# Moving four pieces of work in a two-layer attention kernel: first weight split, one maximum tile, Pool's bias issue, the last sums

**Profiler page.** How to read it: one execution, slowest core, us unless ns; L and a number is a source line. 1 busy time by engine, 2 the same in 40 slices (tenths; PEclk the granted TensorE clock), 3 DMA queues, 4 the chain that set the end, 5 groups by cost and what they waited for, 6 DMA issues and landing times.

```text
span 793.8 us, 9822 instructions; the slowest of 8 cores (783.8 to 793.8 us)
## 1 busy us (share of the span) xinstructions
PE 751.8 (95%) x3770; PEld 518.7 (65%) x3770; DVE 509.1 (64%) x485; ACT 313.7 (40%) x373; POOL 245.9 (31%) x183
## 2 busy tenths in 40 slices
PE   2899999999899999998998999999999999999898
PEld 1688888998454555444544588688899964544456
DVE  4966733036688888887885964875310667888693
ACT  1522523112355555555554620524221045555540
POOL 0212112200455445543444330141211033544530
PEclk9999999999999999999999999999999999999999
DMA  8198589379756666676657742187763697887652
GB/s 241 41 246 270 157 279 308 119 213 214 225 116 174 185 176 194 142 210 121 205 89 197 187 164 78 57 210 221 217 236 124 181 288 237 218 245 152 188 114 79
DMA packets 65822, 145.22 MB, mean 183 GB/s; under 512 B 11344, under 2 KB 31952, under 8 KB 63824
## 3 DMA queue, kind: packets, MB, share of 16 engines
q1 hardware_dynamic: 57584, 135.38, 56.3%
q0 software_dynamic: 3904, 6.97, 5.0%
q10 hardware_dynamic: 4288, 2.25, 4.3%
HBM read 105.47 MB, written 35.13 MB: 177 GB/s over the span
## 4 chain that ended last, share of the span: by engine, by line
PE 71%; DVE 9%; DMA 9%; issue 6%; POOL 2%; ACT 2%; POOLq 0%; SPq 0%; ACTq 0%; DVEq 0%
PE ps L648 14%; PE ps L650 14%; PE ps L649 14%; PE ps L681 7%; PE ps L713 7%; PE ps L700 6%; PE ps L703 5%; DMA R<-r_scratch 4%; DVE nmax L1119 4%; DMA R<-q_scratch 3%; DVE accs L1135 2%; PE ps L796 2%; DMA attn<-in_x 1%; POOL accs L1360 1%; ACT R_float L955 1%
## 5 line engine op out<-in xcount | busy, mean ns | idle before, releaser
L1119 DVE TENSOR_REDUCE nmax<-ps 128x1 f32<-128x1024 f32 x144 | 174.8, 1214 | 130.4 <-PE ps L681 130.4
L648 PE MATMUL ps<-R 128*128 128x512 f32 (+1 forms) x648 | 222.3, 343 | 2.5 <-DVE R L1238 2.4
L650 PE MATMUL ps<-R 128*128 128x512 f32 (+1 forms) x648 | 221.5, 342 | 0.0
L649 PE MATMUL ps<-R 128*128 128x512 f32 (+1 forms) x648 | 221.3, 342 | 0.0
L955 ACT ACTIVATE R_float<-ps 128x1024 f32<-128x1024 f32 x144 | 142.5, 1023 | 151.8 <-PE ps L703 151.7
L713 PE MATMUL ps<-R_float,images 128*64 128x512 f32 x576 | 139.3, 605 | 1.3 <-ACT spare L939 1.3
L648 PEld LDWEIGHTS ps<-R 128*128 128x128 f32 x648 | 122.5, 189 | 23.9 <-issue 5.8
L649 PEld LDWEIGHTS ps<-R 128*128 128x128 f32 x648 | 122.5, 189 | 15.0
L650 PEld LDWEIGHTS ps<-R 128*128 128x128 f32 x648 | 122.6, 189 | 14.1
L1371 POOL TENSOR_TENSOR R<-wraw,R 128x1536 fp32r<-128x1536 f32 x17 | 61.9, 3644 | 205.5 <-ACT R L939 186.7
L681 PE MATMUL ps<-Kmax,R 128*128 128x512 f32 x288 | 99.6, 427 | 7.0 <-DVE nmax L1119 4.9
(11 more groups left out here) (65 smaller groups left out, 579.8 us busy)
## 6 DMA issues: line engine op xcount, KB each, us to landing
wraw<-in_wqkv SPq DMA_DIRECT2D x18, 768.0 KB, 8.0
R<-r_scratch SPq DMA_DIRECT2D x54, 256.0 KB, 4.9
k_scratch<-R SPq DMA_DIRECT2D x12, 1024.0 KB, 6.0
R<-k_scratch SPq DMA_DIRECT2D x24, 512.0 KB, 8.2
R<-q_scratch SPq DMA_DIRECT2D x18, 512.0 KB, 7.2
R<-q_scratch SPq DMA_DIRECT2D x32, 256.0 KB, 6.3
q_scratch<-R SPq DMA_DIRECT2D x12, 512.0 KB, 10.7
r_scratch<-R SPq DMA_DIRECT2D x24, 256.0 KB, 6.8
```

Of the source, the lines that this page charges most:

```text
L648: pe.matmul(out, a[0], b[0], start=first, stop=False)
L649: pe.matmul(out, a[0], b[1], start=False, stop=False)
L650: return pe.matmul(out, a[1], b[0], start=False, stop=last)
L1119: dve.tensor_reduce(nmax[:, n % 2, j:j + 1], D(1) if spare and j % 2 else D(2), AX_X, ALU.max, negate=True).then_inc(max_taken, 1)
```

**Old kernel.**

- times of three runs: 794.89, 797.85, 878.9 us (median 797.85)
- profiled execution, its own time: 795.61 us
- its span, slowest core (2): 793.8 us (cores: 783.8 to 793.8)
- TensorE busy: 751.8 us (95%)
- VectorE busy: 509.1 us (64%)
- ScalarE busy: 313.7 us (40%)
- Pool busy: 245.9 us (31%)
- chain that ended last, by engine: PE 71%, DVE 9%, DMA 9%, issue 6%, POOL 2%, ACT 2%

**Computes.**

```python
def attention(x, Wqkv, bqkv, Wproj, bproj, rel_pos_h, rel_pos_w):   # x: (4, 32, 32, 768)
    q, k, v = split_heads(x @ Wqkv + bqkv)                 # (48, 1024, 64) each; layer 0 has no bqkv
    rel_h = einsum('bhwc,hkc->bhwk', q, Rh)                # Rh, Rw: gathered from rel_pos
    rel_w = einsum('bhwc,wkc->bhwk', q, Rw)
    bias = (rel_h[..., :, None] + rel_w[..., None, :]).reshape(48, 1024, 1024)
    attn = softmax(q @ k.T * 64 ** -0.5 + bias)
    return merge_heads(attn @ v) @ Wproj + bproj

x = x + attention(group_norm(x), ...)   # layer 0
x = x + attention(group_norm(x), ...)   # layer 1
```

**Modification.** It does four things. The low part of the first weight chunk is computed in three pieces (row 0, rows 1 and 2, rows 3 to 5) between the image's tiles, instead of in two halves of which the first stood ahead of the image; Pool's split of the second chunk waits for the last of the image's low parts. A fifteenth maximum tile goes in the V stage, two of them behind step (3, 4), and the one behind the first scores goes. In passes 0, PASSES-2 and PASSES-1 of each layer Pool issues the second of its two bias loads ahead of its first sum; in the others the order stays. The last pass's sums go through TensorE after three rows of the projection instead of two.

```diff
-FIRST_MAX = {(3, 4): (0, 0), (3, 5): (0, 1), (4, 0): (0, 2), (5, 0): (0, 3), ... (5, 4): (1, 4), (5, 5): (1, 5)}
+FIRST_MAX = {(3, 4): ((0, 0), (0, 1)), (3, 5): ((0, 2),), (4, 0): ((0, 3),), (5, 0): ((0, 4),), ...
+             (5, 4): ((1, 5),), (5, 5): ((1, 6),)}
+W_FIRST_AT = {1: (1, CT // 2), 5: (CT // 2, CT)}
 ...
                     if l == 0 and k < CT // 2:
-                        pe.wait_ge(w_half, 1)
+                        pe.wait_ge(w_part, 1 if k == 0 else 2)
 ...
-                    if (d, k) in FIRST_MAX:
-                        n, tile = FIRST_MAX[d, k]
+                    for n, tile in FIRST_MAX.get((d, k), ()):
 ...
                         pe.wait_ge(max_taken, steps_before(l, 1) + STEPS - LATE - 1)
                     scores(l, 0, u, guarded=False)
-                max_tile(l, 1, STEPS - LATE - 1)
 ...
-                for k in range(2):
+                for k in range(CT // 2):
                     pe.wait_ge(al_ready, CT * l + k + 1)
                     for m in range(2):
                         y_step(m, k)
                 sums(l, PASSES[l] - 1)
-                for k in range(2, CT - 1):
+                for k in range(CT // 2, CT - 1):
 ...
+            def first_w_low(a, b):
+                dve.tensor_tensor(wsplit(0, 1)[:, a:b, :], wraw[:, 0, a:b, :], wsplit(0, 0)[:, a:b, :],
+                                  ALU.subtract).then_inc(ws_ready if b == CT else w_part, 1)
+
             def x_split(n, image):
                 shift_out(n)
                 x_norm(n, *X_ORDER[n][0], image)
+                if n == 0:
+                    dve.wait_ge(wh_ready, 1)
+                    first_w_low(0, 1)
                 for i, (k, half) in enumerate(X_ORDER[n]):
                     if i + 1 < 2 * CT:
                         x_norm(n, *X_ORDER[n][i + 1], image)
                     x_low(n, i, k, half)
-                    if n == 0 and i == 1:
-                        dve.tensor_tensor(wsplit(0, 1)[:, CT // 2:, :], ... ALU.subtract).then_inc(ws_ready, 1)
+                    if n == 0 and i in W_FIRST_AT:
+                        first_w_low(*W_FIRST_AT[i])
 ...
-            dve.wait_ge(wh_ready, 1)
-            dve.tensor_tensor(wsplit(0, 1)[:, 0:CT // 2, :], ... ALU.subtract).then_inc(w_half, 1)
             x_split(0, first_x)
 ...
-                max_take(l, 1, STEPS - LATE - 1)
+                max_take(l, 1, STEPS - LATE - 1, spare=True)
 ...
             inverse_deviation(0)
-            pool.wait_ge(ws_ready, 1)
 ...
                 for j in range(1 + l, 9):
+                    if l == 0 and j == 1:
+                        pool.wait_ge(xs_ready, 2 * CT)
                     w_low(l, j)
 ...
                     load_bias_rows(pool, l, n, 2, bias_loaded[n % 2][0])
-                    add_even(l, n, 2)
+                    sum_first = 0 < n < PASSES[l] - 2
+                    if sum_first:
+                        add_even(l, n, 2)
                     pool.wait_ge(sc_done, steps_before(l, n) + 4)
                     load_bias_rows(pool, l, n, 3, bias_loaded[n % 2][1])
+                    if not sum_first:
+                        add_even(l, n, 2)
```

More of the change, by code:

```diff
@@ L60 @@
 V_PLACE = (0, 1, 2, 3, 0, 3)
-FIRST_MAX = {(3, 4): (0, 0), (3, 5): (0, 1), (4, 0): (0, 2), (5, 0): (0, 3), (4, 1): (0, 4), (5, 1): (0, 5), (4, 2): (0, 6),
-             (5, 2): (0, 7), (4, 3): (1, 0), (5, 3): (1, 1), (4, 4): (1, 2), (4, 5): (1, 3), (5, 4): (1, 4), (5, 5): (1, 5)}
+FIRST_MAX = {(3, 4): ((0, 0), (0, 1)), (3, 5): ((0, 2),), (4, 0): ((0, 3),), (5, 0): ((0, 4),), (4, 1): ((0, 5),),
+             (5, 1): ((0, 6),), (4, 2): ((0, 7),), (5, 2): ((1, 0),), (4, 3): ((1, 1),), (5, 3): ((1, 2),), (4, 4): ((1, 3),),
+             (4, 5): ((1, 4),), (5, 4): ((1, 5),), (5, 5): ((1, 6),)}
 V_ORDER = [(d, k) for d in range(4) for k in range(CT)] + [(d, k) for k in range(4) for d in (4, 5)] + [
@@ L283, in two_layers @@
         wh_ready = sem("wh_ready")
-        w_half = sem("w_half")
+        w_part = sem("w_part")
         ws_ready = sem("ws_ready")
@@ L1247, in x_split @@
                     x_low(n, i, k, half)
-                    if n == 0 and i == 1:
-                        dve.tensor_tensor(wsplit(0, 1)[:, CT // 2:, :], wraw[:, 0, CT // 2:, :], wsplit(0, 0)[:, CT // 2:, :],
-                                          ALU.subtract).then_inc(ws_ready, 1)
+                    if n == 0 and i in W_FIRST_AT:
+                        first_w_low(*W_FIRST_AT[i])
             def y_out(l, m, first, count):
@@ L1297, in _ @@
             group_deviation(0)
-            dve.wait_ge(wh_ready, 1)
-            dve.tensor_tensor(wsplit(0, 1)[:, 0:CT // 2, :], wraw[:, 0, 0:CT // 2, :], wsplit(0, 0)[:, 0:CT // 2, :],
-                              ALU.subtract).then_inc(w_half, 1)
             x_split(0, first_x)
```

**After the run.** Change in run time: -0.34%.

| | before | changed |
|---|---|---|
| median of 17 runs | 797.53 us | 795.73 us |
| lowest | 794.89 us | 792.05 us |
| ratio, 95% interval | | 0.9966 (0.995 to 0.9983) |
| profiled execution: its own time, span of the slowest core | 795.61, 793.8 us | 796.3, 794.5 us |
| mean over the eight cores of their spans | 789.7 us | 788.8 us |

A forecast was written before the change was run, and what follows sets the result against it. TensorE was taken as busy 95% of the span, so only its gaps could be won: 2 + 1 + 6.5 + 2 = 11.5 us at most, less about 2, taken as 9 us from 796.5, giving 787.5 us, range 782 to 793.

The forecast's parts named there:

- First weights and Pool's split: Start of layer 0: Pool's split no longer slows VectorE and the first weight split leaves the image's way; about 2 us, once.
- The fifteenth tile moved ahead: Entry to attention, each layer: last separate maximum tile and a 1.41 us wait go; only 0.5 us a layer taken.
- Pool's bias issue ahead of its sum: First and last two passes: issuing 2.3 us sooner cuts the scores' 9.9 us of bias-row waits by about 6.5 us.
- The clock: After both long score waits, pairs at 0.85 us spacing suggest the lower clock; shorter waits return some 2 us more.
- Last sums a row later: End of each layer: the last projection row waits for what follows from these sums, so nothing net.
- TensorE fills a wait of about 1 us: Step within the last sums' term: with the sums a row later, TensorE fills a wait of about 1 us.
- Less about 2 for what turns into other waits.: Deduction from the summed gains of 11.5 us at most: about 2 us reappear as other waits.

**Why the prediction was wrong.**

The outcome: the change won 0.34% (0.995 to 0.9983), 2.7 us, where 9 us, to 787.5 us, had been forecast, in a range of 782 to 793. The main cause is that, by one profile of each kernel, about 7 us were won and some 6 us of them lost again between the first exponential of each layer's last pass and the end of that layer's projection. Two losses make up 5.3 us of that: TensorE's sums placed a projection row later cost 2.2 us (0.9 in layer 0, 1.3 in layer 1), and the faster last-but-one passes ran into the small DMAs that spread the reciprocals of the sums, so that from the third on the exponentials of the last pass came 1.7 us later behind its first in layer 0 and 1.4 us in layer 1. With the residual's loads held back from those DMAs and the sums put back, the kernel took 0.9898 (0.9884 to 0.9911) of the time before: 8.1 us won. The residual's loads alone held back gave 0.9943 (0.9921 to 0.9964), the sums alone put back 0.9951 (0.9928 to 0.9973). The stages below are means over the eight cores; a pass has eight steps, and its last two loads of bias rows, issued by Pool, are what the scores of steps 4 and 6 wait for.

- **First weights and Pool's split, "about 2 us, once".** Right. With this part alone undone the kernel took as long as before the change (1.0001, 0.9989 to 1.0014), so it is worth 2.8 us by the times and 2.1 us by the first exponential, which came at 191.7 us with it and at 193.8 without. The normalisation that had taken 3.72 us beside Pool's split takes 0.54 us. The rule that bears on this is in the Trainium skill, SBUF — State Buffer, section "Who interferes with whom": VectorE, in an instruction of its two-port modes, and GpSimd contend for a shared pair of ports, which the first to issue holds for its whole instruction. The rows agree: the 3.72 us instruction started 0.7 us behind Pool's 4.17 us one and ends within 0.3 us of it. How much of the gain is this and how much the first weight split's new place, no run tells.
- **The fifteenth tile moved ahead, "0.5 us a layer".** With Pool's new order in place it was worth nothing: with the tile put back the ratio was 0.9961 (0.9948 to 0.9975) against 0.9966. The mechanism had been named, that step 4 waits for bias rows anyway, but it was sized as a cap on the gain and not as a new loss. In layer 0 the first two steps came 2.7 us sooner and the next two 2.3 us later. In layer 1 the next two came 2.75 us later: on the slowest core TensorE then idled 3.5 us in one piece, and from the end of that wait on four cores of eight ran at the lower of the two clock levels for up to 6.8 us. With the tile put back none did.
- **Pool's bias issue ahead of its sum, "should remove about 6.5 us".** This step failed most. With the order alone put back the ratio rose from 0.9966 (0.995 to 0.9983) to 0.9978 (0.9965 to 0.9991), which is about 1 us and not clear of noise. The issue does come sooner and wins 1.0 us in pass 10 and 1.1 us in pass 16; but in the last passes it loses 1.0 and 1.5 us again, and in pass 0 nothing was won by it beside the tile (20.57 us with the old order and 20.59 with the new). There the two parts had been added up although they take away the same wait, that of step 6: pass 0 took 23.1 us before, 20.6 with the tile moved alone, 21.0 with the order alone and 20.6 with both, and what held in the last was step 4's bias rows. The forecast took each wait in front of a score as time that would leave the span, and followed no chain beyond it. The output of a pass is taken by ScalarE only when VectorE has normalised the one before; that waits for four small DMAs that spread the reciprocals. In the last but one pass they are issued into projection weights and residual, the last of them 14.2 or 14.3 us behind the pass's first exponential, to land at 22.9 before and 23.2 in the change; and the normalisation starts at 23 us whether the pass takes 19.8 us or 17.8. Holding the residual's loads back let it start 1.2 us sooner in layer 0, and the third exponential of the last pass came 1.1 us (layer 0) and 0.8 us (layer 1) sooner; what holds the other 0.6 us of each layer is not shown.
- **The clock, "some 2 us more come back".** On the whole it went the other way. The stretches at the lower level in pass 10 went (three cores had one before and took 21.3 to 21.7 us for the pass, the five without it 18.4 to 19.6; none had one after, and one core had one in pass 11), but new ones came, most at the entry of layer 1, two in pass 14. Added up over the eight cores the trace has 31 us at the lower level before and 58 us in the change, the drop at the very end of the span left out.
- **Last sums a row later, "nothing net".** It cost 2.2 us by the stages; put back where the residual's loads are held back too, they brought the ratio from 0.9943 to 0.9898, with intervals apart. The step that failed is "TensorE fills a wait of about 1 us": what was to fill it, the third projection row, needs an operand that VectorE computes behind the same addition that the sums wait for. At the end of layer 1 TensorE waited 2.28 us for that operand, and 1.71 us for the addition when the sums came first; and the sums, which had run while the operand was computed, now come on top.
- **"Less about 2 for what turns into other waits."** The mis-sized term: it was some 6 us, all in the two stages that begin with a layer's last pass. (The sum as written, 11.5 less 2, gives 9.5 us and not 9, which changes nothing here.)

Open: pass 14, a middle pass of layer 1 whose order wasn't touched, took 21.0 us before and 21.8 to 22.8 in the profiles of the changed kernel and of all six made from it. The slowest core of the changed kernel waits there 3.09 us for bias rows and runs at the lower clock level for 3.4 us from 698.8 on:

```profile
697.37 0.73 PE L702 MATMUL ps<-R 128*128 128x512 f32 x2 [3.09 <-DMA R<-r_scratch]
```

No run isolates this, and one profile for each kernel doesn't rule out chance.

**What to carry to other kernels.**

A wait that ends on a DMA is worth its length only up to the next chain with a fixed latency: before counting it, look one pass on for whatever is timed from an event that doesn't move, here the reciprocals' way through DMA to the normalisation. Work put into a wait has to have its operands ready before what the wait is for; check which engine produces both and in what order. And where the DMA engines are busy 98% of a stretch, saved engine time can come back as one longer idle piece: here 2.7 us won in two steps were lost in the next two, and in layer 1 the clock fell besides. And two parts of a change that shorten the way to the same wait are not to be added up: have a term for each wait, not for each part.

**What the runs showed of the hardware.**

- Pool's small power operation (128x1) took 1.22 us while VectorE ran a 0.96 us subtraction of two operands, and 0.57 us when VectorE was idle.
- A bias load of 128 KB issued by Pool took 8.6 us until TensorE could go on at the entry of layer 1, with a DMA share of 0.98; the median of three such loads around pass 10 was 3.3 us from issue to landing.
- The four small DMAs that spread the reciprocals land 4.4 us after their issue at best and 10.1 us at worst on the slowest core of the changed kernel. In the last but one passes, with projection weights and residual on SyncE's queue, they took 5.7 to 10.1 us over the eight cores. The Trainium skill, DMA: Bandwidth & Descriptors, section "Queues, rings and completion order", has each DMA engine go round the queues for which it has work, a packet at a time. The run that loads the residual later agrees in so far as the small ones came sooner with less beside them; none shows the packets' order.
- With a 3.5 us idle piece of TensorE, up to 645.0 us in the changed kernel's slowest core, went 6.8 us at the lower clock level, from 644.1 on. Before the change the longest wait at a score, 2.87 us up to 422.6, went with 3.4 us at that level, from 422.2 on.
